# A graph network in one kernel: VectorE's order of work in a turn of the edge sweep, with the degrees in sixteen steps

## The edit

In turns from 5 on, VectorE's order changes: the four one-hots of a turn, which stood together between the third product and the low keys, are made one ahead of the mask, one between the mask with the first product and the second product, and two behind the node work. The copy of the query window moves from ahead of the second product to behind the third. The node work moves from the end of the turn to a place between that copy and the last two one-hots, so ahead of the low keys. The degrees, made before in four rounds of four operations (turns 6, 9, 12, 15), are made in sixteen turns (5 to 20) with one operation each; their factors follow in turn 21 instead of 17, and SyncE stores them in turn 22 instead of 20. The biases of `h` are added in turns 22, 24, ... 44 instead of 10, 12, ... 32, those of `x` in turns 23, 25, ... 45 instead of 35, 37, ... 57.

```diff
-    BIAS_H, BIAS_X = 10, 35
-    DEGREES = 6
-    assert BIAS_H + 2 * NPC <= BIAS_X and BIAS_X <= BEGIN + 9
+    DEGREES = 5
+    BIAS_H, BIAS_X = DEGREES + 17, DEGREES + 18
+    assert BIAS_X <= BEGIN + 5
...
-                if q == BEGIN - 7:
+                if q == BEGIN - 5:
                     sp.wait_ge(s_deg, 4)
...
-            def onehot(q):
-                if q >= OS:
+            def onehot(q, columns=range(4)):
+                if q >= OS and 0 in columns:
                     dve.wait_ge(s_seg, q - OS + 1)
-                for c in range(4):
+                for c in columns:
                     last = dve.tensor_scalar(oh[:, q % OS, c, :], iota[:, :], dstT[:, q, c:c + 1], None, ALU.is_equal)
-                last.then_inc(s_oh, 1)
+                if 3 in columns:
+                    last.then_inc(s_oh, 1)
...
-            def block_degrees(w):
-                dve.wait_ge(s_kmm, 3)
-                link(dve.tensor_scalar(T_b, Dd, float(w), None, ALU.is_equal))
-                dve.tensor_reduce(degw[:, 0, :, w], by_block(T_b), AX.X, ALU.add)
-                link(dve.tensor_tensor(by_block(T_c), by_block(T_b), win[:, :, :, 1], ALU.mult))
-                last = dve.tensor_reduce(degw[:, 1, :, w], by_block(T_c), AX.X, ALU.add)
-                link(last)
+            def degree_step(w, k):
+                if k == 0:
+                    dve.wait_ge(s_kmm, 3)
+                    link(dve.tensor_scalar(T_b, Dd, float(w), None, ALU.is_equal))
+                elif k == 1:
+                    link(dve.tensor_reduce(degw[:, 0, :, w], by_block(T_b), AX.X, ALU.add))
+                elif k == 2:
+                    link(dve.tensor_tensor(by_block(T_c), by_block(T_b), win[:, :, :, 1], ALU.mult))
+                else:
+                    link(dve.tensor_reduce(degw[:, 1, :, w], by_block(T_c), AX.X, ALU.add))
...
+            def node_work(q):
+                if DEGREES <= q < DEGREES + 16:
+                    degree_step((q - DEGREES) // 4, (q - DEGREES) % 4)
+                if q == DEGREES + 16:
+                    block_factors()
+                if BIAS_H <= q < BIAS_H + 2 * NPC and (q - BIAS_H) % 2 == 0:
+                    bias_h0_piece((q - BIAS_H) // 2)
+                if BIAS_X <= q < BIAS_X + 2 * NPC and (q - BIAS_X) % 2 == 0:
+                    bias_x_piece((q - BIAS_X) // 2)
+                if q == BIAS_X + 2 * NPC:
+                    link(dve.tensor_tensor(bc[:, B_L1, :], bc[:, B_L1, :], bc[:, B_L1B, :], ALU.add))
+                piece_steps(q)
+
             def turn_in_step(q):
                 u = q + 2 - LAG
                 add(q - 1)
                 if SLOT.get(q - 1, " ")[0] == "A":
                     read_A_piece(SLOT[q - 1][1], slot_bank(q - 1))
+                if q + 2 < NQ:
+                    onehot(q + 2, (0,))
                 if u < STEPS:
                     mask_operand(u)
                     weighed_operand(u, 0)
-                if q - 1 + LEAD < NQ:
-                    q_window(q - 1 + LEAD)
+                if q + 2 < NQ:
+                    onehot(q + 2, (1,))
                 if u < STEPS:
                     weighed_operand(u, 1)
                     weighed_operand(u, 2)
+                if q - 1 + LEAD < NQ:
+                    q_window(q - 1 + LEAD)
+                node_work(q)
                 if q + 2 < NQ:
-                    onehot(q + 2)
+                    onehot(q + 2, (2, 3))
                 if u < STEPS:
                     lo_operand(u)
...
                 else:
                     turn_in_step(q)
-                if DEGREES <= q < DEGREES + 12 and (q - DEGREES) % 3 == 0:
-                    block_degrees((q - DEGREES) // 3)
-                if q == DEGREES + 11:
-                    block_factors()
...
-                piece_steps(q)
```

## What the kernel has to compute

```python
h = relu(layernorm(x))
# layer 0: message network over edges, mean by destination, update network
msg_in = concat([h[src], h[dst], edge_attr])
msgs = maximum(msg_in @ mW1 + mb1, 0.0) @ mW2 + mb2
agg = segment_sum(msgs, dst, N)
cnt = segment_sum(ones, dst, N)
agg = agg / clip(cnt, 1.0)[:, None]
upd = maximum(concat([h, agg]) @ uW1 + ub1, 0.0) @ uW2 + ub2 + h
x = x + layernorm(upd) * gamma + beta
# layer 1: x = x + h @ W1 + b1 + segment_sum(h[src], dst) @ W2 + b2
# layer 2: messages weighed by deg(edge_weight); layer 3: by the degree; each with h = relu(layernorm(x))
```

## Where the time went without the edit

| | |
|---|---|
| median of 3 runs | 913.08 us (908.39 to 915.04) |
| the profiled execution, its time and its span | 912.11 us, 910.3 us |
| TensorE busy | 830.6 us (91%) |
| VectorE busy | 633.4 us (70%) |
| ScalarE busy | 504.4 us (55%) |
| GpSimd busy | 509.5 us (56%) |
| the gathers, 416 (GpSimd) | from 39 us or a little before to 590 us of the span |

### Profiler output for the unedited kernel

One profiled execution on the slowest core, in us unless ns is written; L12 is line 12 of the kernel. 1 busy time (PEld: TensorE's weight loads), 2 busy tenths in 40 slices (PEclk: granted clock), 3 DMA queues, 4 the chain that ended last, 5 costly groups with the idle time before them and its releaser, 6 DMA issues.

```text
span 910.3 us, 18961 instructions
## 1 busy us (share of the span) xinstructions
PE 830.6 (91%) x6949; PEld 774.1 (85%) x6949; DVE 633.4 (70%) x1769; ACT 504.4 (55%) x1005; POOL 509.5 (56%) x496
## 2 busy tenths in 40 slices
PE   4539878699999989999999998999999999999996
PEld 4439878699899989999998998978899888898886
DVE  7449999678799996998887988648741311127663
ACT  4226656477587776877777877734353011115874
POOL 8577777777777777777777777771210000014110
PEclk9669989899999999999999999999999999999999
DMA  6534546666756655566555665582148777686501
GB/s 176 163 85 128 163 144 177 131 205 204 223 169 189 203 171 157 181 178 206 180 173 166 191 183 178 156 270 73 46 181 327 295 294 293 237 289 204 152 24 29
DMA packets 104976, 163.68 MB, mean 180 GB/s; under 512 B 14698, under 2 KB 65425, under 8 KB 104878
## 3 DMA queue, kind: packets, MB, share of 16 engines
q1 hardware_dynamic: 91230, 134.19, 44.5%
q0 software_dynamic: 13648, 28.21, 12.2%
HBM read 107.92 MB, written 54.43 MB: 178 GB/s over the span
## 4 chain that ended last, share of the span: by engine, by line
POOL 41%; PE 38%; issue 13%; DVE 4%; DMA 3%; ACT 1%; SPq 0%; DVEq 0%; POOLq 0%
POOL room L816 40%; PE ps L1960 15%; PE ps L1945 14%; PE ps L1929 2%; DMA room<-p_rows,idx 2%; PE ps L1785 2%; PE ps L1786 1%; PE ps L1799 1%; PE ps L1721 1%; PE ps L1818 1%; PE ps L1816 1%; POOL pair L816 1%; DMA x<-in_x 1%; PE ps L1824 1%; DMA rest<-degrees 0%
## 5 line engine op out<-in xcount | busy, mean ns | idle before, releaser
L816 POOL DMA_INDIRECT room<-p_rows,idx x416 | 426.9, 1026 | 132.2 <-issue 125.0
L1785 PE MATMUL ps<-room,ident 128*128 128x128 f32 x832 | 174.8, 293 | 40.5 <-DMA room<-p_rows,idx 39.6
L1785 PEld LDWEIGHTS ps<-room,ident 128*128 128x128 f32 x832 | 131.6, 199 | 44.8 <-DMA room<-p_rows,idx 35.3
L1786 PE MATMUL ps<-room 128*128 128x128 f32 x832 | 166.6, 283 | 0.0
L1321 DVE TENSOR_TENSOR room<-room,Wp 128x800 bf16<-128x800 bf16 x294 | 158.9, 569 | 3.4
L1816 PE MATMUL ps<-room 128*128 128x200 bf16 x784 | 158.2, 254 | 2.3 <-ACT room L986 2.3
L1818 PE MATMUL ps<-room 128*128 128x100 bf16 x1568 | 157.9, 208 | 0.0
L1818 PEld LDWEIGHTS ps<-room 128*128 128x128 bf16 x1568 | 145.0, 98 | 3.8
L1960 PE MATMUL ps<-room,h 128*128 128x256 f32 (+1 forms) x650 | 133.5, 367 | 0.0
L1786 PEld LDWEIGHTS ps<-room 128*128 128x128 f32 x832 | 132.1, 200 | 0.0
L1960 PEld LDWEIGHTS ps<-room,h 128*128 128x128 f32 x650 | 117.7, 190 | 13.9
(11 more groups left out here) (195 smaller groups left out, 1074.0 us busy)
## 6 DMA issues: line engine op xcount, KB each, us to landing
weight_blocks<-room SPq DMA_DIRECT2D x49, 800.0 KB
room<-weight_blocks SPq DMA_DIRECT2D x11, 3200.0 KB
room<-dst_row SPq DMA_DIRECT2D x52, 256.0 KB
count_blocks<-room SPq DMA_DIRECT2D x49, 200.0 KB
room<-count_blocks SPq DMA_DIRECT2D x6, 1600.0 KB
room<-p_rows,idx POOLq DMA_INDIRECT x416
first_c<-count_blocks SPq DMA_DIRECT2D x4, 1600.0 KB, 11.2
room<-weight_blocks SPq DMA_DIRECT2D x2, 2000.0 KB
```

The source lines that it names most:

```text
L816: return pool.indirect_dma_start(to, None, table, bass.IndirectOffsetOnAxis(ap=at, axis=axis))
L1785: pe.matmul(to, ident[:, :], G[:, n % GS, c, :], start=True, stop=False)
L1786: last = pe.matmul(to, sT[:, n % TS, 128 * c:128 * c + 128], Qr[:, n % QS, :], start=False, stop=True)
```

## A guess before measuring

The prediction took GpSimd's 416 gathers to bound the sweep, lengthened 36 us by VectorE, nearly 18 us of it by node work; counting a third of that as gained, 6 us off, it named 907 us, range 896 to 918.

## On the chip

New time over old: 1.0053, so slower.

The changed kernel takes 917.61 us (median of 11 runs, 914.68 to 920.44) against 913.08 us; the ratio is 1.0053, with a 95% interval of 1.0032 to 1.0073. It is about half a per cent slower, and 917.61 lies just inside the range that was given, on the other side of no change than the 907 us that were named.

What follows compares the result with a forecast made beforehand.

Steps and rivals of the forecast that it cites:

- the range that was given: For the whole changed kernel: 896 to 918 us.
- the 907 us that were named: Predicted time of the whole changed kernel, with 6 us taken off.
- What binds: Edge sweep, turns 5 to 103: 416 gathers, 426.9 us busy, set the pace; the change acts only through their length.
- The price of a node operation: At gathers' beginnings: a 0.41 us bias lengthens a gather by its own length; about half of 60 hit, 12 us.
- the 18 us of the estimate: Gathers' lengthening by node work: 6 us from four rounds of degree steps, 12 us from node operations.
- a third, 6 us: Part of the nearly 18 us counted as gained in the sweep, since the engines' turns drift and lock anew.
- The step that failed: Gathers' lengthening in the sweep: beyond 6 us for degrees and 12 us for node operations, the rest was called small.
- its own 36 us of lengthening: All 416 gathers of the sweep: 0.086 us each beyond 0.94 us, at a mean of 1.026 us.
- The way to a slower kernel: Sweep: node steps and separated one-hots both fall on gathers' beginnings, 10 us more, 923 us; slower had chance 0.12.
- The second step that failed: Degrees in the sweep: ready four turns later, stored two turns later; only a hidden SyncE wait of 3 us was expected.
- The SyncE wait: At the degrees' store and load: SyncE may wait 3 us, hidden because gathers run six turns ahead.

## Afterwards

### Why the prediction was wrong in its direction, and where it was right

**The main cause.** The kernel's sweep goes at the pace of GpSimd's 416 gathers, and a gather that takes 0.94 us undisturbed is lengthened by a two-input VectorE operation that runs about 0.1 us after its start (1.47 us where the low keys' equality ran then). The change moved these collisions instead of removing them. Over the trace, node work's part of the lengthening fell from 15.0 to 2.3 us, but the low keys' part rose from 2.4 to 15.2 us and the mask's from 2.8 to 6.0 us. The gathers' sum rose by 2.4 us and the profiled time by 2.6 us. With an operation of another kind in the low keys' place in the changed kernel, their 15.2 us went and the kernel took 904.64 us instead of 917.61.

**What binds: right.** The prediction had the gathers set the sweep's pace, and the change act only through their length. That held in the eight kernels measured: their sum went from 416.0 to 452.7 us and the time from 904.89 to 941.13 us, while the time less that sum stayed between 485 and 490 us. In the fastest ones it begins to give way: the gathers hold 40% of the chain that ended last in the kernel before, and 17% where a batch-norm statistic was added behind the low keys (906.60 us).

**The price of a node operation, and that it would be missed ahead of the low keys: right.** A bias 0.16 us into a gather left it at 0.94 us. Of the 15.0 us that node work cost, not the 18 us of the estimate, 12.7 us went, where a third, 6 us, had been counted on.

**The step that failed: what comes in the node work's place.** The sum subtracted the node hits and added nothing: it called what was not node work small, and left it as it was, though its own 36 us of lengthening less 18 us for the node work left 18 us. Low keys, mask and products are not harmless: low keys that run at the instant cost what is left of them, up to 0.53 us, more than a node step's 0.41 us. In the kernel before, the low keys often ended 0.09 us after the instant, which hid it. The trace of the kernel before had this already: its products' hits add up to 7.8 us. The way to a slower kernel that the prediction named, to 923 us, had the node steps and the one-hots hit; it was the low keys and the mask, and the one-hots' part is under 1 us.

**The second step that failed: the schedule as neutral.** The new turns of degrees and biases were taken to change nothing but the time of the store. Alone, with the order of the kernel before inside each turn, they took 916.64 us (ratio 1.0045, 1.0021 to 1.0069), and node work's lengthening rose from 15.0 to 18.6 us, as 19 bias operations instead of 10 are sat out directly behind the low keys. The whole change has ratio 1.0053 (1.0032 to 1.0073). So the measured loss is already there with the schedule, and the new order inside a turn adds nothing that can be measured: it gives back as much as it takes. Why more of the biases are hit in those turns was not tested and stays open.

**The SyncE wait: right in kind.** A wait of about 3 us for the degrees' store had been expected, and 6.6 us were measured; no gather is listed as waiting for it.

**What the parts do together.** The parts do not add up. In the changed kernel, putting the node work back behind the low keys gave 941.14 us, and putting the one-hots back together, with the window's copy in its old place, gave 930.76 us, although each is one step back to a kernel of 913 us. Each new order finds another place against the gathers: with the node work put back, gathers start 0.12 to 0.14 us into the low keys over and over (55 times from 84 us on) and are lengthened by 0.42 us, or by some 0.77 us where they sit out the node operation behind too.

**Which operations hold a gather.** The Trainium skill, "SBUF — State Buffer", section "Who interferes with whom", says that GpSimd and VectorE share one pair of ports as an exclusive lock, and that a VectorE instruction with two inputs in SBUF contends with a GpSimd instruction that reads SBUF, while a `tensor_reduce` never contends. The traces agree with that rule on these kinds: the low keys' equality and the biases lengthen gathers (1.36 to 1.71 us), a product did so at 249.70 us of the changed kernel (1.19 us), and batch-norm statistics and reductions do not (0.94 us in all 20 gathers that met a reduction). Two inputs are not the whole of it: the degree comparison has one, and directly behind the low keys it was sat out in full (1.55 us); a one-hot, also with one, cost up to 0.08 us in the kernel before. The same section infers that descriptor generation is not held up by a `tensor_tensor`; here gathers through an index are, by 0.88 us at a product of the degrees in the kernel before, and the measurement decides.

### What to carry to other kernels

Where GpSimd issues the gathers that set the pace, list the VectorE operations that lengthen a gather (here those with two inputs in SBUF, and some with one) and look in the timeline which of them runs just behind each gather's start: price every one of them by its rest, not only the one that is to be moved. An order is good if operations that were seen to hold nothing (here statistics, reductions and copies) stand at that instant, and directly behind a long one that does hold; an added statistic of 0.28 us behind the low keys gained 5.6 us here. As each order falls against the gathers anew, test each combination as a whole, since its parts' effects do not add.

### What the runs showed of the hardware

- An indirect gather takes 0.94 us, and is held up only around one instant about 0.1 us after its start: a bias with two inputs that began 0.16 us in left it at 0.94 us, and one that began 0.10 us in, behind a copy, at 0.95 us.
- A gather that waits does not always come next. At the same phase, 0.09 us before the low keys' end, it took 1.36 us with a bias directly behind the low keys and 1.02 us with a batch-norm statistic in between. With 0.45 us of the low keys left, 23 of 33 gathers sat out the two-input operation behind too (about 1.71 us) and 10 did not (1.36 us). Between two products of a turn none of 32 in the kernel before did (0.99 us). What decides is open.
- The two engines fall into a few phases against each other, so that the same collision comes back many times: the same work of VectorE made gathers' sums from 426.9 to 452.7 us by order and schedule alone.
